# Split weight loads over two queues, three-step raw tile 1, and two expert sums per tile in a fused ViT kernel

**Trace summary.** The page is one execution under the profiler, slowest core; times in us unless marked ns, Lnnn a source line. Parts: engine busy times, 40 slices in busy tenths (PEclk is TensorE's granted clock), DMA queues, the critical chain, the costliest instruction groups (busy, mean ns, idle before and its releaser), DMA issues.

```text
span 66.2 us, 1275 instructions
## 1 busy us (share of the span) xinstructions
PE 60.9 (92%) x388; PEld 52.3 (79%) x388; DVE 48.8 (74%) x150; ACT 28.5 (43%) x97; POOL 26.6 (40%) x67
## 2 busy tenths in 40 slices
PE   5995689999999999999999999999999999999930
PEld 4644368999999999998678888888888887887920
DVE  0019495659999696897926899869969988899860
ACT  0382273097786789999560283271413101000000
POOL 4022009436646469919081658704572360000000
PEclk9999999999999999999999999999999999999997
DMA  0999999999700000000000000002000200102002
GB/s 0 265 405 355 367 398 394 299 410 404 280 0 0 10 0 0 10 0 0 10 0 0 0 0 0 0 1 70 0 5 4 67 10 15 64 0 79 0 0 79
DMA packets 3300, 6.62 MB, mean 100 GB/s; under 512 B 354, under 2 KB 1630, under 8 KB 3294
## 3 DMA queue, kind: packets, MB, share of 16 engines
q1 hardware_dynamic: 2745, 5.74, 24.3%
q10 hardware_dynamic: 549, 0.80, 3.5%
HBM read 5.92 MB, written 0.63 MB: 99 GB/s over the span
## 4 chain that ended last, share of the span: by engine, by line
PE 80%; DMA 9%; DVE 5%; ACTq 1%; issue 1%; DVEq 0%
PE bank L621 14%; PE bank L623 13%; PE bank L622 13%; DMA rows<-rows_in 9%; PE bank L691 7%; PE bank L703 4%; PE bank L644 4%; DVE acc L602 4%; PE bank L732 3%; PE bank L657 3%; PE bank L655 3%; PE bank L658 3%; PE bank L727 2%; PE bank L713 2%; PE bank L680 2%; PE bank L739 2%
## 5 line engine op out<-in xcount | busy, mean ns | idle before, releaser
L602 DVE SCALAR_TENSOR_TENSOR acc<-bank,weights,acc 128x256 f32<-128x256 f32 (+1 forms) x40 | 19.1, 482 | 1.6
L621 PE MATMUL bank<-ew_hi,xn_hi 128*128 128x512 f32 (+5 forms) x52 | 18.9, 364 | 0.0
L623 PE MATMUL bank<-ew_hi,xn_lo 128*128 128x512 f32 (+5 forms) x52 | 17.8, 343 | 0.0
L622 PE MATMUL bank<-ew_lo,xn_hi 128*128 128x512 f32 (+5 forms) x52 | 17.8, 343 | 0.0
L621 PEld LDWEIGHTS bank<-ew_hi,xn_hi 128*128 128x128 f32 (+1 forms) x52 | 9.6, 184 | 1.5
L623 PEld LDWEIGHTS bank<-ew_hi,xn_lo 128*128 128x128 f32 (+1 forms) x52 | 9.6, 184 | 1.4
L622 PEld LDWEIGHTS bank<-ew_lo,xn_hi 128*128 128x128 f32 (+1 forms) x52 | 9.6, 184 | 1.0
L375 POOL TENSOR_SCALAR var_eps<-moments 128x1 f32<-128x1 f32 (+1 forms) x10 | 2.8, 276 | 12.3 <-DVE moments L495 12.1
L370 POOL TENSOR_TENSOR ew_lo<-ew_raw,ew_hi 128x256 fp32r<-128x256 f32 (+1 forms) x7 | 5.9, 862 | 1.1 <-ACT ew_hi L408 0.6
L377 POOL TENSOR_TENSOR rstd<-var_eps,minus_half 128x1 f32<-128x1 f32 (+1 forms) x10 | 5.8, 582 | 0.8
L489 DVE TENSOR_TENSOR wl_lo<-wl_raw,wl_hi 128x512 fp32r<-128x512 f32 (+1 forms) x3 | 2.2, 743 | 4.8 <-ACT wl_hi L408 4.7
(11 more groups left out here) (94 smaller groups left out, 123.2 us busy)
## 6 DMA issues: line engine op xcount, KB each, us to landing
ew_raw<-expert_w SPq DMA_DIRECT2D x3, 512.0 KB, 10.0
x_raw<-x_t SPq DMA_DIRECT2D x3, 384.0 KB, 7.5
wqkv_raw<-wqkv_in SPq DMA_DIRECT2D x1, 384.0 KB, 7.1
out<-acc SPq DMA_DIRECT2D x3, 128.0 KB
wl_raw<-w_and_x ACTq DMA_DIRECT2D x1, 376.0 KB, 5.0
wl_raw<-w_and_x SPq DMA_DIRECT2D x1, 376.0 KB, 4.5
x_raw<-x_t SPq DMA_DIRECT2D x1, 342.0 KB, 5.9
late<-late_in SPq DMA_DIRECT2D x1, 317.0 KB, 7.8
```

Of the source, the lines that this page charges most:

```text
L602: nc.vector.scalar_tensor_tensor(out=acc[0:n, t, :], in0=bank_of("y", i)[0:n, first + j * D:first + (j + 1) * D], scalar=weights[0:n, t, e ...
L621: nc.tensor.matmul(out_ap, stat_hi, mov_hi, start=start, stop=False)
L622: nc.tensor.matmul(out_ap, stat_hi, mov_lo, start=False, stop=False)
L623: return nc.tensor.matmul(out_ap, stat_lo, mov_hi, start=False, stop=stop)
```

**Old kernel.**

- three executions: 68.18, 68.30, 69.67 us
- profiled execution: 68.24 us, span 66.2 us, mean granted TensorE clock 0.994
- TensorE (PE) busy: 60.9 us (92%), 388 matmuls
- VectorE (DVE) busy: 48.8 us (74%)
- ScalarE (ACT) busy: 28.5 us (43%)
- GpSimd (POOL) busy: 26.6 us (40%)
- the chain that ended last: PE 80%, DMA 9%, DVE 5%
- TensorE waits named by the trace: 0.9 us for the table, 0.8 us at the start, 0.7 us for a weight piece

**Computes.**

```python
h = einsum('bnf,df->bnd', patches(x), W_lin) + b_lin          # F = 768, D = 256
h = concat([cls_tok, class_token, h]) + position_embeddings    # 16 x 38 x 256
n = layernorm(h); Q, K, V = n @ Wq.T + bq, n @ Wk.T + bk, n @ Wv.T + bv
h = h + softmax(causal(Q @ K.T) / sqrt(128)) @ V @ Wo.T + bo
n = layernorm(h); g = softmax(n @ gate_w + gate_b)             # 8 experts
w = g * (g >= 0.1); w = w / sum(w)
h = h + sum(w[:, e:e+1] * (n @ expert_w[e] + expert_b[e]) for e in range(8))
```

**Modification.**

1. Each of the four pieces of the embedding weights is loaded as two transfers of 64 partitions, the top half on SyncE's queue and the lower half on ScalarE's, in the order 0, 1, 2, 3 on both. A piece is complete when both have landed (32 instead of 16 on its semaphore).
2. Tile 1's tokens come as two transfers of three chunks each, on the two queues, behind the weights. The table's rows move to SyncE's queue, behind the weights.
3. Tile 1's raw embedding is three steps of two chunks (RAW_CUTS). Two of them stand ahead of the one-hot product that completes tile 0, one behind it.
4. The expert sum of a tile is kept in two accumulators. The even one starts from the residual and takes experts 0, 2, 4, 6; the odd one starts as a copy of the bias product, made by ScalarE, and takes 1, 3, 5. A merge on VectorE adds the two, and expert 7 is added last.
5. The step lists of all engines and the use of the banks are new; a few roundings and low parts move between engines.

```diff
+RAW_CUTS = ((0, 2), (2, 2), (4, 2))
     "sync": (
-        "load_wl.0 load_wl.2 load_x.1 load_x.2 load_wqkv.0 load_x.3 load_late.0 load_x.4 load_onehot.0 "
-        "load_eb.0 load_ew.0 load_ew.1 load_ew.2 load_ew.3 load_ew.4"),
+        "load_wl_top.0 load_wl_top.1 load_wl_top.2 load_wl_top.3 load_rows.0 load_x1.1 load_x.2 load_wqkv.0 "
+        "load_x.3 load_late.0 load_x.4 load_onehot.0 load_eb.0 load_ew.0 load_ew.1 load_ew.2 load_ew.3 "
+        "load_ew.4"),
     "tensor": (
...
-        "warm_up.10 warm_up.11 warm_up.12 embed_raw.0 embed_raw.1 embed_raw.2 embed_raw.3 embed_add.0 "
-        "embed_raw.4 embed_hi.0 embed_add.1 embed_hi.1 embed_lo.0 turn1.0 embed_lo.1 "
-        "bvo.0 embed_add.2 embed_hi.2 qk.0 embed_hi.3 embed_lo.2 embed_lo.3 turn1.1 embed_add.3 v.0 scores.0 "
+        "warm_up.10 warm_up.11 warm_up.12 embed_raw.0 embed_raw.1 embed_raw.2 embed_raw.3 embed_raw.4 "
+        "embed_add.0 embed_raw.5 embed_raw.6 embed_hi.0 embed_add.1 embed_lo.0 bvo.0 turn1.0 embed_hi.1 "
+        "embed_hi.2 qk.0 v.0 embed_hi.3 turn1.1 scores.0 embed_lo.1 embed_lo.2 embed_add.2 turnp.0 embed_lo.3 "
...
     "scalar": (
-        "load_wl.1 load_wl.3 load_rows.0 load_turn.0 "
-        "wl_hi.0 wl_hi.1 wl_hi.3 onehot.0 x_hi.0 bv.0 x_hi.1 x_hi.3 copy_x1.0 x_hi.5 onehot.1 eb_hi.0 ew_hi.0 "
...
+        "load_wl_low.0 load_wl_low.1 load_wl_low.2 load_wl_low.3 load_x1.0 load_turn.0 wl_hi.0 wl_hi.3 "
+        "onehot.0 bv.0 x_hi.0 x_hi.1 x_hi.2 x_hi.3 copy_x1.0 x_hi.4 onehot.1 eb_hi.0 copy_qk.0 x_hi.5 "
...
     "vector": (
...
+        "add_y.3 add_o.4 x2_lo.2 stats2.4 merge.0 add_y.4 logits.2 x2_lo.3 add_y.5 pick.2 add_y.6 logits.3 "
+        "add_y.7 x2_lo.4 pick.3 add_y.8 merge.1 add_y.9 add_y.10 logits.4 add_y.11 add_y.12 add_y.13 pick.4 "
+        "merge.2 add_y.14 add_y.15 add_y.16 add_y.17 add_y.18 merge.3 add_y.19 add_y.20 add_y.21 add_y.22 "
+        "add_y.23 add_y.24 merge.4 add_y.25"),
...
-        acc = sb("acc", [P, TILES, D])
+        acc = sb("acc", [P, 2, TILES, D])
...
-            if stage == "load_wl":
+            if stage in ("load_wl_top", "load_wl_low"):
                 c, chunks = WL_CUTS[i]
-                engine.dma_start(wl_raw[:, c:c + chunks, :], w_and_x[:, c:c + chunks, :]).then_inc(wl_in[i], 16)
+                side = slice(0, P // 2) if stage == "load_wl_top" else slice(P // 2, P)
+                engine.dma_start(wl_raw[side, c:c + chunks, :], w_and_x[side, c:c + chunks, :]).then_inc(wl_in[i], 16)
+            elif stage == "load_x1":
+                cols = slice(i * HALF * OWN, (i + 1) * HALF * OWN)
+                engine.dma_start(x_raw[:, cols], x_t[:, cols]).then_inc(x1_in[i], 16)
...
+                elif stage == "start_acc":
+                    n = SLOTS_OF[i]
+                    act.wait_ge(biased, i + 1)
+                    nc.scalar.copy(acc[0:n, 1, i, :], bank_of("bias", i)[0:n, 0:D]).then_inc(acc_ready, 1)
...
-                elif stage == "start_acc":
-                    n = SLOTS_OF[i]
-                    dve.wait_ge(biased, i + 1)
-                    nc.vector.tensor_tensor(acc[0:n, i, :], bank_of("bias", i)[0:n, 0:D], h2[0:n, i, :],
-                                            ALU.add).then_inc(acc_ready, 1)
+                elif stage == "merge":
+
+                    n = SLOTS_OF[i]
+                    dve.wait_ge(y_added, EXPERTS * i + EXPERTS - 1)
+                    nc.vector.tensor_tensor(acc[0:n, 0, i, :], acc[0:n, 0, i, :], acc[0:n, 1, i, :],
+                                            ALU.add).then_inc(merged, 1)
                 elif stage == "add_y":
...
                     for j, e in enumerate(es):
-                        if e > 0:
-                            dve.wait_ge(y_added, EXPERTS * t + e)
+                        chain = 0 if e == EXPERTS - 1 else e % 2
+                        before = acc[0:n, chain, t, :]
+                        if e == 0:
+                            before = h2[0:n, t, :]
+                        elif e == 1:
+                            dve.wait_ge(acc_ready, t + 1)
+                        elif e == EXPERTS - 1:
+                            dve.wait_ge(merged, t + 1)
+                        else:
+                            dve.wait_ge(y_added, EXPERTS * t + e - 1)
                         nc.vector.scalar_tensor_tensor(
-                            out=acc[0:n, t, :], in0=bank_of("y", i)[0:n, first + j * D:first + (j + 1) * D],
-                            scalar=weights[0:n, t, e:e + 1], in1=acc[0:n, t, :], op0=ALU.mult,
+                            out=acc[0:n, chain, t, :],
+                            in0=bank_of("y", i)[0:n, first + j * D:first + (j + 1) * D],
+                            scalar=weights[0:n, t, e:e + 1], in1=before, op0=ALU.mult,
                             op1=ALU.add).then_inc(y_added, 1)
...
-                    pe.wait_ge(x_in[1] if t else wl_in[cut], 16)
-                    c0, chunks = (0, FC) if t else WL_CUTS[cut]
+                    if t:
+                        pe.wait_ge(x1_in[RAW_CUTS[cut][0] // HALF], 16)
+                        pe.wait_ge(x1_in[(sum(RAW_CUTS[cut]) - 1) // HALF], 16)
+                    else:
+                        pe.wait_ge(wl_in[cut], 32)
+                    c0, chunks = RAW_CUTS[cut] if t else WL_CUTS[cut]
```

More of the change, by code:

```diff
@@ L76 @@
     "sync": (
-        "load_wl.0 load_wl.2 load_x.1 load_x.2 load_wqkv.0 load_x.3 load_late.0 load_x.4 load_onehot.0 "
-        "load_eb.0 load_ew.0 load_ew.1 load_ew.2 load_ew.3 load_ew.4"),
+        "load_wl_top.0 load_wl_top.1 load_wl_top.2 load_wl_top.3 load_rows.0 load_x1.1 load_x.2 load_wqkv.0 "
+        "load_x.3 load_late.0 load_x.4 load_onehot.0 load_eb.0 load_ew.0 load_ew.1 load_ew.2 load_ew.3 "
+        "load_ew.4"),
     "tensor": (
         "warm_up.0 warm_up.1 warm_up.2 warm_up.3 warm_up.4 warm_up.5 warm_up.6 warm_up.7 warm_up.8 warm_up.9 "
[12 rows of a table removed]
[12 rows of a table added]
         "expert.49 expert.50 expert.51"),
     "scalar": (
[8 rows of a table removed]
-    "vector": (
[10 rows of a table removed]
[9 rows of a table added]
+    "vector": (
[10 rows of a table added]
     "gpsimd": (
-        "wl_lo.0 rstd1.0 x_lo.1 rstd1.1 rstd1.2 ew_lo.5 rstd1.3 ew_lo.10 ew_lo.7 rstd1.4 rstd2.0 ew_lo.1 "
-        "ew_lo.8 ew_lo.14 rstd2.1 ew_lo.6 weights.0 rstd2.2 rstd2.3 weights.1 rstd2.4 weights.2 weights.3 "
-        "weights.4"),
+        "rstd1.0 x_lo.1 rstd1.1 ew_lo.0 rstd1.2 rstd2.0 rstd1.3 rstd1.4 ew_lo.5 weights.0 rstd2.1 ew_lo.14 "
+        "rstd2.2 rstd2.3 weights.1 rstd2.4 weights.2 weights.3 weights.4"),
 }
 BANK_USE = (
[9 rows of a table removed]
[9 rows of a table added]
 )
@@ L258, in build @@
         wl_in = [sem(f"wl_in{i}") for i in range(len(WL_CUTS))]
+        x1_in = [sem(f"x1_in{half}") for half in range(2)]
         x_in = [sem(f"x_in{t}") for t in range(TILES)]
@@ L289, in build @@
         biased, acc_ready, y_done, y_added = sem("biased"), sem("acc_ready"), sem("y_done"), sem("y_added")
+        merged = sem("merged")
         split_of = {"wl_hi": (wl_part, wl_raw, wl_hi), "x_hi": (x_part, x_raw, x_hi),
@@ L296, in wait_loaded @@
             loaded = {"wl_hi": wl_in[i:], "x_hi": x_in[i // 2 + RAW_TILES:], "ew_hi": ew_in[i // DC:]}[stage][0]
-            engine.wait_ge(loaded, 16)
+            engine.wait_ge(loaded, 32 if stage == "wl_hi" else 16)
         def wait_part(engine, stage, i):
@@ L343, in _ @@
                 n = SLOTS_OF[t]
-                sp.dma_start(out[START[t]:START[t] + n, :], acc[0:n, t, :]).then_inc(out_stored, 16)
+                sp.dma_start(out[START[t]:START[t] + n, :], acc[0:n, 0, t, :]).then_inc(out_stored, 16)
             sp.wait_ge(out_stored, 16 * TILES)
@@ L595, in _ @@
                         dve.wait_ge(weights_ready, t + 1)
-                        dve.wait_ge(acc_ready, t + 1)
+                        dve.wait_ge(h2_ready, t + 1)
                     else:
```

**After the run.** Slower: a run takes 2.6% more time than it did.

| | before | after |
|---|---|---|
| median of the executions | 68.38 us (68.18 to 69.67) | 70.05 us (69.92 to 70.32) |
| ratio, 95% interval | | 1.026 (1.021 to 1.031) |
| profiled execution, span | 68.24 us, 66.2 us | 69.97 us, 68.0 us |
| PE / DVE / ACT / POOL busy | 60.9 / 48.8 / 28.5 / 26.6 us | 63.3 / 48.1 / 31.2 / 22.2 us |

The account below looks back on a forecast made before the run. The prediction took TensorE to bound the kernel: 68.3 us, less 1.6 us at the start and 0.3 us of gaps in the middle, plus 0.2 us in the tail, gives 66.6 us, between 65.5 and 67.8 us.

Parts of the forecast that it names:

- TensorE bounds the kernel: Whole kernel: from 8.6 us to the last matmul's end at 63.4 us, waits stay on TensorE nearly without a break.
- the waits go: Start: two TensorE waits vanish, 1.6 us, and weight pieces landing earlier may give up to 0.7 us more.
- 1.6 us gained: Start: tile 2's first products begin at 9.6 to 9.9 us, held by its tokens and cast; 1.6 us gained.
- The middle keeps most of it: Middle: keeps most of the 1.6 us gained at the start; short hidden gaps give 0.3 us more.
- Two sums relieve VectorE: VectorE's adds: roughly 0.15 us saved on each of some 30, mostly securing the start's gain since VectorE isn't the bound.
- The merge costs 0.2 us in the tail: Last tile: merge between experts 6 and 7 ends the last add 0.9 us after TensorE, not 0.7; 0.2 us lost.
- The strongest way to end slower: Start: eight smaller transfers issue longer, delay tile 2, table and turn matrix over 1 us; 68.9 us, chance of slower 0.06.

**Why the prediction was wrong.**

The main cause of the loss: the embedding weights were loaded as eight half-size transfers instead of four, and the DMA engines, fully busy in both cases, moved 224 to 268 GB/s instead of 353 to 411 from 3.2 to 8.0 us. With the same 1.56 MB to move first, the last piece arrived at 8.41 us instead of 6.19 us, and TensorE, which bounds the kernel, started its later work late. The changed kernel took 70.05 us (1.026 times the kernel before); with the weights back in four transfers and all else changed, 67.7 us (0.995); with the split as the only change to the kernel before, 70.9 us (1.041).

1. *TensorE bounds the kernel; time is won only where its work starts earlier or behind its end.* Right. The difference of the last adds, 1.84 us, is 1.42 us of a later start of tile 2, 0.24 us in the middle and 0.18 us in the tail. It is plainest with the split as the only change: tile 2 started 2.90 us later, and the last product 2.91 us later.

2. *The weights land first and in order, the waits go, and the pieces may come up to 0.7 us earlier; the bytes ahead of tile 2 are as many as before.* This is the step that failed. The bytes were the same (1.56 MB from 1.6 us to the last piece), but I took the rate as the same too, and it was 230 GB/s instead of 339. The last piece came 2.22 us later, not earlier. The transfers also took longer to issue: four in 2.46 us on SyncE's queue, where two whole ones take 0.86 us, so the table and tile 1's tokens were asked for at 3.22 and 3.51 us instead of 1.64 and 1.63 us. I took "the weights first in the queue" for "the weights sooner". The Trainium skill says it outright in "DMA: Bandwidth & Descriptors", section "Rules for kernel authors": of two transfers to disjoint halves of the partitions, "Don't bother", use one over 128. The trace agrees with the advice, 70.05 us against 67.7 us. It gives as reason that both spread over the same 16 engines and so serialize; that alone would explain no gain, not the loss seen here.

3. *Two thirds of tile 1 ahead of the one-hot product; tile 2's products start at 9.6 to 9.9 us, 1.6 us gained.* Measured 12.64 us. By the step list and the trace it is one third, four of 12 products; that cost nothing, since with whole transfers TensorE didn't wait there. Even with whole transfers it was 10.21 us, a gain of 1.01 us. There TensorE never waits after piece 2, which came at 5.84 us, no earlier than before. Four chunks of tile 0, six of tile 1, at two matmuls per chunk and 0.216 us between starts, plus 0.12 us for the one-hot product, are 4.4 us: 5.86 + 4.4 = 10.3 us. I had set the bound by tile 2's tokens, and it was still the weights.

   TensorE's own rate was in no term of the sum, and it matters: in the profile of the changed kernel its first products ran at half rate, by my estimate 0.6 us of the delay of tile 2. It is not the main cause. With the split, the last tile's merge moved forward and TensorE at full rate by 6.25 us, tile 2 started at 12.79 us (70.41 us). The opposite case exists too: with whole transfers, the last piece at 6.30 us and TensorE at half rate, tile 2 started at 12.27 us in one execution of 69.53 us. How many of the changed kernel's executions (69.92 to 70.32 us) started at half rate is not known.

4. *The middle keeps most of it and gives 0.3 us more.* It gave nothing: tile 2's first product to the last product took 51.91 us before, 52.15 us after, 52.19 us with whole transfers. The new order costs 0.24 to 0.28 us there. Without the split, then, the terms are 1.01 - 0.28 - 0.18 = 0.55 us gained, not 1.7 us.

5. *Two sums relieve VectorE by about 0.15 us an add and are worth nothing by themselves.* Right in both halves. Six adds in a row of the changed kernel:

```profile
52.74 2.44 DVE L624 SCALAR_TENSOR_TENSOR acc<-bank,weights,acc 128x256 f32<-128x256 f32 x6
```

   2.44 / 6 = 0.41 us an add, against 0.54 us with one sum. Put alone into the kernel before, the two sums gave 68.48 us beside 68.42 us.

6. *The merge costs 0.2 us in the tail.* Right: the last add ends 0.86 us after the last product instead of 0.68 us. Moving the last merge ahead of expert 6's add left 0.80 us; VectorE's own adds then fill the same place.

7. *The strongest way to end slower: smaller transfers issue longer and hold up later operands, 68.9 us.* Half right, given 6 chances in 100 and sized too small. It counted a longer issue and a delay of over 1 us of later operands, but not that the weights themselves would come 2.2 us later; by an estimate from the rates, the longer issue is some 0.3 us of that, and the slower transfer the rest.

Not settled is why the half-size transfers are slow. Halves by columns over all partitions (70.38 us) and halves of even and odd partitions (70.39 us) are as slow as top and lower halves. Six transfers of a whole chunk (188 KB), shared between the same two queues, are not (68.27 us; 335 to 374 GB/s in a profile of one execution of 69.67 us). So it is neither the half of the partitions that a transfer covers nor the sharing of a piece between queues. It isn't the size alone either: the slowest stretch of the changed kernel, 224 GB/s, had only 188 KB transfers of weights left. Nor does a fixed price for each transfer fit: on ScalarE's queue a third weight transfer added 2.3 us of engine time and a fourth, with halves of the partitions, 13.2 us. What remains is that full partitions with full rows were fast and both other shapes slow; whether eight full transfers would be fast wasn't tried.

And a high rate is not enough. In that profile with six transfers the last piece came at 8.26 us in spite of it, because 2.11 MB were moved before it was complete instead of 1.56 MB.

**What to carry to other kernels.**

Before splitting a load to get its first part sooner, compare the rate while it runs: a DMA share near 1 with fewer GB/s says that the engines get less done, not that they lack work. Look also at how many bytes were moved before the operand that is waited for. Of the shapes tried here, whole chunks of full partitions and full rows were the only ones without the loss, also when two queues shared them. When an order is tuned for one arrival of its data, price the arrival first, since a chain bound on TensorE passes a late start on to the end (2.90 us in, 2.91 us out with the split alone), and put no hope in relieving an engine that doesn't set the pace.

**What the runs showed of the hardware.**

- Eight transfers of 64 partitions (four of 94 KB, four of 188 KB) held the DMA engines fully busy at 224 to 268 GB/s, where four over 128 partitions had 353 to 411; per packet time ScalarE's queue moved 15.4 bytes per ns instead of 21.6. The Trainium skill, "SBUF — State Buffer", section "Door 1: The DMA port swizzle", has only half of the 16 memory ports reached by partitions 0 to 63. By its formula even partitions reach all ports, so by that page the even and odd halves should have recovered the rate. They moved 235 to 304 GB/s, 269 over the whole stretch against 247 with top and lower halves, and took 70.39 us. At this size the measurement doesn't bear the ports out as the main cause.
- Issuing a transfer over 64 partitions took longer than one over 128: a median of 0.58 us on SyncE's queue and 0.62 us on ScalarE's, against 0.40 and 0.43 us. With half rows over 128 partitions it was 0.42 and 0.46 us, so it goes with the partitions and not with the bytes.
- TensorE ran at half rate through the start of the changed kernel's profiled execution while the granted clock column showed 1.00. Its weight loads over the raw weights, first for tile 0 and then for tile 1:

```profile
L671 PEld LDWEIGHTS bank<-wl_raw x12: 263/311/317, 3.5 to 9.4; 128*114 128x114 f32 x12
...
L671 PEld LDWEIGHTS bank<-wl_raw,x_raw x12: 176/178/228, 9.9 to 12.4; 128*114 128x114 f32 x12
```

   Matmuls started 0.43 us apart, at 6.69, 7.11 and 7.54 us, twice the 0.216 us of the kernel before. That fits the lower of the two clock levels, although the column says otherwise. The products at 3.51 and 4.07 us were already slow, and then TensorE was idle for 0.99 us until 5.69 us, waiting for piece 1. With the last tile's merge moved forward, and the weights as late, four such products took 1.12 us at 6.25 us, the full rate. Why the one execution starts slow and the other doesn't is not shown. Read the distance between starts, not only the clock column.
